# A 16-head attention with its product with values moved one pipeline step later and its step reordered on four engines

## The edit

The product with values of batch b-1 moves from the end of step b to the beginning of the next step, behind the scores; it is computed for the batch whose output projection stands in the same step. Its 16 matmuls no longer go in two pairs of column groups one after the other, but through all four groups in turn, after one wait for all four copies of the transposed probabilities. The steps are reordered: TensorE begins with the transpose of the normalised x, then scores, product with values, projections, first transposes, the addition of the negated maximum, second transposes, output projection, third and fourth transposes. ScalarE copies groups 0, 2 and 3 and VectorE group 1 (before: 0, 1, 3 and 2), and VectorE makes the masked keys and the next normalised x right after the maximum. The router's transposes go into another PSUM bank, and their logits follow one step later instead of two.

```diff
     ROUTE, LATE = EARLY + 2, HBATCH + 2
-    TRANSPOSE_STEPS = (ROUTE + 2, ROUTE + 3, ROUTE + 4, LATE + 1)
-    LOGITS_STEPS = tuple(t + 2 for t in TRANSPOSE_STEPS)
+    TRANSPOSE_STEPS = (ROUTE + 2, ROUTE + 3, ROUTE + 4, LATE + 2)
+    LOGITS_STEPS = tuple(t + 1 for t in TRANSPOSE_STEPS)
...
+                    if front:
+
+                        wait(act, s["xt_in_psum"], b + 2)
+                        wait(act, s["proj_in_psum"], b)
+                        nc.scalar.copy(xt[:, nxt, :], m.psum[:, 6, 0:S]).then_inc(s["xt_ready"], 1)
...
                     if tail:
...
                             nc.scalar.copy(ot[:, :], m.psum[:, 7, 0:S]).then_inc(s["ot_ready"], 1)
...
-                    if back:
-                        copy_group(b, 0)
-                        copy_group(b, 1)
-                    if middle:
-                        wait(act, s["shifted"], b + 1)
-                        wait(act, s["pt_in_psum"], (b - 1) * NG)
-                        nc.scalar.activation(e[:, par, :, :].rearrange("p (j h) k -> p j (h k)", h=HG),
-                                             m.psum[:, 0:NG, 0:HG * KC], ACT.Exp, scale=DK ** -0.5).then_inc(s["exp_ready"], 1)
+                    if middle:
+                        if isinstance(b, int) and b == 0:
+                            act.wait_ge(s["zeroed"], 1)
+                        wait(act, s["v_in_psum"], b + 1)
+                        if front:
+                            wait(act, s["proj_in_psum"], b + 2)
+                        wait(act, s["ot_in_psum"], b - 1)
+                        nc.scalar.copy(vpad[:, par, :, 0:DK], m.psum[0:KC, 6, 3 * S:4 * S].rearrange("p (h d) -> p h d", d=DK))\
+                            .then_inc(s["v_ready"], 1)
                     if front:
                         wait(act, s["proj_in_psum"], b + 2)
                         wait(act, s["scores_done"], b)
...
-                    if middle:
-                        if isinstance(b, int) and b == 0:
-                            act.wait_ge(s["zeroed"], 1)
-                        wait(act, s["v_in_psum"], b + 1)
-                        wait(act, s["ot_in_psum"], b - 1)
-                        nc.scalar.copy(vpad[:, par, :, 0:DK], m.psum[0:KC, 6, 3 * S:4 * S].rearrange("p (h d) -> p h d", d=DK))\
-                            .then_inc(s["v_ready"], 1)
...
+                    if back:
+                        copy_group(b, 0)
+                    if at in TRANSPOSE_STEPS:
+                        g = TRANSPOSE_STEPS.index(at)
+                        act.wait_ge(s["route_xt_in_psum"], g + 1)
+                        wait(act, s["route_logits"], g - 1)
+                        nc.scalar.copy(r.xts[:, g % 2 * GT:(g % 2 + 1) * GT], m.psum[:, 5, :]).then_inc(s["route_xts"], 1)
+                    if middle:
+                        wait(act, s["shifted"], b + 1)
+                        wait(act, s["pt_in_psum"], (b - 1) * NG)
+                        nc.scalar.activation(e[:, par, :, :].rearrange("p (j h) k -> p j (h k)", h=HG),
+                                             m.psum[:, 0:NG, 0:HG * KC], ACT.Exp, scale=DK ** -0.5).then_inc(s["exp_ready"], 1)
+                    if back:
+                        copy_group(b, 2)
                         copy_group(b, 3)
...
+                    if front:
+
+                        wait(dve, s["q_ready"], b + 2)
+                        wait(dve, s["v_ready"], b + 1)
+                        kin = m.psum[:, 6, 2 * S:2 * S + KC].unsqueeze(1).to_broadcast([D, HG, KC])
+                        mask = m.group_mask[:, :].unsqueeze(2).to_broadcast([D, HG, KC])
+                        nc.vector.scalar_tensor_tensor(ktm[:, nxt, :, :], kin, m.bias_columns[:, 1:2] if layer == 0 else 0.0,
+                                                       mask, ALU.add, ALU.mult).then_inc(s["k_ready"], 1)
+                    if ahead(b, front):
+                        wait(dve, s["xt_in_psum"], b + 1)
+                        nc.vector.tensor_scalar(xn[:, par, :], m.x[:, b + 2, :], m.rstd[:, bass.ds(b + 2, 1)],
+                                                m.shift[:, bass.ds(b + 2, 1)], ALU.mult, ALU.add).then_inc(s["xn_ready"], 1)
+                    if back:
+                        wait(dve, s["pt_in_psum"], (b - 1) * NG + 2)
+                        wait(dve, s["ot_in_psum"], b - 1)
+                        nc.vector.tensor_copy(pt[:, HG:2 * HG, :], m.psum[0:KC, 5, :].rearrange("p (h s) -> p h s", s=S)).then_inc(pt_read[1], 1)
...
-                    if back:
-                        wait(dve, s["pt_in_psum"], (b - 1) * NG + 3)
-                        wait(dve, s["ot_in_psum"], b - 1)
-                        nc.vector.tensor_copy(pt[:, 2 * HG:3 * HG, :], m.psum[0:KC, 4, :].rearrange("p (h s) -> p h s", s=S)).then_inc(pt_read[2], 1)
...
+                    if front:
+
+                        wait(pe, s["xn_ready"], b + 2)
+                        wait(pe, s["q_ready"], b + 1)
+                        wait(pe, s["k_ready"], b + 1)
+                        wait(pe, s["v_ready"], b)
+                        nc.tensor.transpose(m.psum[:, 6, 0:S], xn[:, nxt, :], m.ident[:, :]).then_inc(s["xt_in_psum"], 1)
...
-                    if front:
-
...
+                    if tail:
+
+                        wait(pe, s["v_ready"], b - 1)
+                        wait(pe, s["x_done"], b - 2)
+                        wait(pe, s["ot_ready"], b - 2)
+                        if at is not None and at - 1 == EXP:
+                            pe.wait_ge(s["route_exp_wanted"], 1)
+                        if at is not None and at - 1 == COUNT:
+                            pe.wait_ge(s["route_counts_read"], 2)
+                        for g in range(NG):
+                            wait(pe, pt_read[g], b - 1)
+                        for h in range(HG):
+                            for g in range(NG):
+                                col = (g * HG + h) * VPAD - h * DK
+                                lhs = vpad[:, par, :, :].rearrange("p h c -> p (h c)")[:, col:col + 32]
+                                last = nc.tensor.matmul(m.psum[32 * g:32 * g + 32, 7, 0:S], lhs, pt[:, g * HG + h, :],
+                                                        start=(h == 0), stop=(h == HG - 1), skip_group_check=True)
+                        last.then_inc(s["ot_in_psum"], 1)
...
+                    projections(b, par, nxt, front, middle)
+                    if back:
+                        transposes(b, nxt, 0)
+                    if middle:
+
+                        wait(pe, s["negmax_ready"], b + 1)
+                        for j in range(NG):
+                            nm = negmax[:, par, :]
+                            nm = nm.unsqueeze(1) if over_heads else nm[:, j * HG:(j + 1) * HG].unsqueeze(2)
+                            last = nc.tensor.matmul(m.psum[:, j, 0:HG * KC].rearrange("p (h k) -> p h k", k=KC), m.ident_bf[:, :],
+                                                    nm.to_broadcast([S, HG, KC]), start=False, stop=True, skip_group_check=True)
+                        last.then_inc(s["shifted"], 1)
+                    if back:
+                        transposes(b, nxt, 1)
                     if tail:
                         wait(pe, s["ot_ready"], b - 1)
...
                         nc.tensor.matmul(m.psum[:, 7, S:2 * S], ot[:, :], wo[:, :], start=True, stop=True).then_inc(s["y_done"], 1)
-                    if over_heads:
-                        projections(b, par, nxt, front, middle)
-                    if back:
-                        transposes(b, nxt, 0)
-                        transposes(b, nxt, 1)
...
-                    if not over_heads:
-                        projections(b, par, nxt, front, middle)
                     if back:
                         transposes(b, nxt, 2)
                         transposes(b, nxt, 3)
-
-
-                        wait(pe, s["v_ready"], b)
-                        wait(pe, s["x_done"], b - 1)
-                        wait(pe, s["ot_ready"], b - 1)
...
-                        for pair in ((0, 1), (2, 3)):
-                            for g in pair:
-                                wait(pe, pt_read[g], b)
-                            for h in range(HG):
-                                for g in pair:
-                                    col = (g * HG + h) * VPAD - h * DK
-                                    lhs = vpad[:, nxt, :, :].rearrange("p h c -> p (h c)")[:, col:col + 32]
-                                    last = nc.tensor.matmul(m.psum[32 * g:32 * g + 32, 7, 0:S], lhs, pt[:, g * HG + h, :],
-                                                            start=(h == 0), stop=(h == HG - 1), skip_group_check=True)
-                        last.then_inc(s["ot_in_psum"], 1)
...
```

More of the change, by code:

```diff
@@ L459, in step @@
                     at = b if routes and isinstance(b, int) else None
+                    if front:
+                        wait(act, s["xt_in_psum"], b + 2)
```

(36 more changed lines are left out.)

## The program it belongs to

```python
x = x + tanh(g_xattn[0]) * L0_xattn(layernorm(x), ctx, ctx, ...)
x = x + tanh(g_ffn[0]) * L0_ffn(...)      # 8 experts, the two best for each token
...
x = x + tanh(g_xattn[2]) * L2_xattn(layernorm(x), ctx, ctx, ...)
...

def L0_xattn(Q_in, K_in, V_in):           # 16 heads, d_k = 8
    Q, K, V = heads(Q_in @ Wq + bq), heads(K_in @ Wk + bk), heads(V_in @ Wv + bv)
    attn = softmax(einsum('bhqd,bhkd->bhqk', Q, K) / sqrt(8), axis=-1)
    return merge(einsum('bhqk,bhkd->bhqd', attn, V)) @ Wo + bo

def L2_xattn(Q_in, K_in, V_in):           # the same without biases, and
    attn = softmax(scores, axis=1)        # the softmax runs over the heads
```

## Where the time went without the edit

| what | value |
|---|---|
| time, median of 3 runs (range) | 1761.18 us (1757.01 to 1761.51) |
| profiled execution, its span | 1759.3 us |
| TensorE busy (matmuls) | 1473.2 us, 84% of the span |
| VectorE busy | 1079.0 us, 61% |
| ScalarE busy | 680.2 us, 39% |
| GpSimd busy | 782.6 us, 44% |
| first and last start of the product with values, layers 0 and 2 together | 42.7 and 924.0 us |
| mean granted TensorE clock, share of full speed | 0.929 |

### Its profile

How to read it: one execution, slowest core, us unless ns; L and a number is a source line. 1 busy time by engine, 2 the same in 40 slices (tenths; PEclk the granted TensorE clock), 3 DMA queues, 4 the chain that set the end, 5 groups by cost and what they waited for, 6 DMA issues and landing times. The chain is left out here.

```text
span 1759.3 us, 34139 instructions
## 1 busy us (share of the span) xinstructions
PE 1473.2 (84%) x10919; PEld 1174.5 (67%) x10919; DVE 1079.0 (61%) x2418; ACT 680.2 (39%) x1663; POOL 782.6 (44%) x1037
## 2 busy tenths in 40 slices
PE   4999884989666777888887887799999999968797
PEld 3778674989555455666663444678787778668784
DVE  4778961413398785777766888355565765445365
ACT  3557452322343323444442332254545444421111
POOL 2454582245384343344342333245454477506445
PEclk9999996999855897999998999699999999989899
DMA  7300004758210000000000000000000000077753
GB/s 191 156 1 1 6 29 141 205 176 263 57 33 7 1 1 1 0 0 0 0 1 1 0 0 0 1 1 0 0 1 1 1 19 14 17 229 211 246 171 89
DMA packets 96486, 100.03 MB, mean 57 GB/s; under 512 B 12149, under 2 KB 69677, under 8 KB 95726
## 3 DMA queue, kind: packets, MB, share of 16 engines
q1 hardware_dynamic: 62322, 69.60, 13.0%
q0 software_dynamic: 8192, 16.79, 3.3%
q10 hardware_dynamic: 25852, 12.09, 2.4%
HBM read 72.23 MB, written 26.21 MB: 56 GB/s over the span
## 5 line engine op out<-in xcount | busy, mean ns | idle before, releaser
L439 POOL TENSOR_TENSOR exp_scores<-exp_scores,softmax_recip 128x308 f32<-128x308 f32 x256 | 181.9, 742 | 233.0 <-DVE softmax_recip L609 232.8
L631 PE MATMUL psum<-identity,exp_scores 128*77 128x128 f32 x1024 | 154.9, 287 | 32.7 <-POOL exp_scores L439 29.8
L1203 PE MATMUL psum<-sorted_transposed_ffn,tile_weights_up_ffn 128*128 128x128 f32 x1280 | 165.3, 284 | 3.9 <-DVE sorted_transposed_ffn L1091 3.8
L1944 POOL TENSOR_TENSOR exp_scores_xattn<-exp_scores_xattn,softmax_recip_xattn 128x1640 f32<-128x1640 f32 x32 | 93.5, 2921 | 162.5 <-DVE softmax_recip_xattn L2117 162.5
L1203 PEld LDWEIGHTS psum<-sorted_transposed_ffn,tile_weights_up_ffn 128*128 128x128 f32 x1280 | 154.7, 198 | 11.2 <-DVE sorted_transposed_ffn L1091 11.0
L631 PEld LDWEIGHTS psum<-identity,exp_scores 128*77 128x77 f32 x1024 | 117.4, 152 | 58.9 <-POOL exp_scores L439 29.3
L454 ACT COPY probs_transposed<-psum 77x512 f32<-77x512 f32 x192 | 111.7, 584 | 113.7 <-PE psum L631 111.6
L977 POOL DMA_INDIRECT gathered_rows_ffn<-sorted_y,slot_ffn x96 | 90.6, 944 | 105.5 <-DMA sorted_y<-expert_rows_ffn 47.3
L719 PE MATMUL psum<-probs_transposed,v_padded 77*32 77x128 f32 x2048 | 129.5, 275 | 8.4 <-ACT probs_transposed L454 6.8
L1213 PE MATMUL psum<-expert_weights_down_ffn,hidden_ffn 128*128 x960 | 123.7, 280 | 3.5 <-issue 3.0
L966 POOL DMA_INDIRECT sorted_x<-xn_ffn,slot_ffn x64 | 61.3, 958 | 139.1 <-DVE slot_ffn L853 120.2
(11 more groups left out here) (367 smaller groups left out, 3415.3 us busy)
## 6 DMA issues: line engine op xcount, KB each, us to landing
tile_weights_up_ffn<-in_L_ffn_packed_dram SPq DMA_DIRECT2D x160, 256.0 KB, 3.2
sorted_rows_ffn<-sorted_x SPq DMA_DIRECT2D x80, 128.0 KB, 3.8
sorted_y<-expert_rows_ffn ACTq DMA_DIRECT2D x80, 128.0 KB
sorted_x<-zeros SPq DMA_DIRECT2D x4, 1280.0 KB, 13.4
x_residual<-in_x_dram SPq DMA_DIRECT2D x4, 512.0 KB, 11.0
expert_weights_down_ffn<-in_L_ffn_packed_dram SPq DMA_DIRECT2D x8, 256.0 KB, 15.3
sorted_x<-xn_ffn,slot_ffn POOLq DMA_INDIRECT x128, 2.2
gathered_rows_ffn<-sorted_y,slot_ffn POOLq DMA_INDIRECT x128, 2.8
```

The lines of the kernel that those rows point to most:

```text
L439: nc.gpsimd.tensor_tensor(e[:, par, heads, :], e[:, par, heads, :], rec.to_broadcast([S, HG, KC]), ALU.mult).then_inc(s["probs_ready"], 1)
L631: last = nc.tensor.transpose(m.psum[0:KC, 4 + g % 2, h * S:(h + 1) * S], e[:, nxt, g * HG + h, :], m.ident[:, :])
L1203: mm = nc.tensor.matmul(m.psum[:, 2 * (n % 2) + half, to:to + SUB], w[:, n % DEPTH, u, at:at + 128], xst[:, n % 2, u * SUB:(u + 1) * SUB], ...
L1944: nc.gpsimd.tensor_tensor(ev, ev, recip[:, par, :].unsqueeze(2).to_broadcast([S, H3, KV]), ALU.mult).then_inc(s["probs_ready"], 1)
```

## On the chip

The edit saved 3.8% of the run time.

| | before | after |
|---|---|---|
| time, median of 4 runs (range) | 1759.1 us (1756.59 to 1761.51) | 1691.89 us (1691.37 to 1692.82) |
| ratio to before, 95% interval | | 0.9615 (0.9598 to 0.9633) |
| span of the profiled execution | 1759.3 us | 1689.7 us |
| TensorE, VectorE busy | 1473.2 and 1079.0 us | 1406.0 and 1081.6 us |

What follows compares the result with a forecast made beforehand. The prediction took TensorE as the bound before and VectorE after. Gains of 37 us in layer 2 and 12 and 7 us in layer 0, together 56 us, gave 1705 us, with 1685 to 1738 us in 8 of 10 cases.

Steps and rivals of the forecast that it cites:

- the reason given for layer 2: In layer 2, TensorE sets the pace and the product with values, spanning 2.38 us, lies on its path.
- TensorE sets the pace in both attentions: Both attentions: TensorE, busy 85.59 of 92 us in layer 0 and 187.35 of 210 in layer 2, bounds the step.
- Four groups at a time take about 1.0 us; that is 0.9 us a step in layer 0, 1.3 in layer 2: Product with values: four column groups at once instead of two shorten it from 1.9 us (layer 0), 2.38 us (layer 2).
- The copies have long ended one step later: Later product in both attentions: part of TensorE's idle 0.5 us (layer 0) and 0.8 us (layer 2) a step goes.
- VectorE becomes the new bound, steps of about 5.9 and 6.5 us: Attentions after the change: VectorE, with 4.7 and 5.6 us of work a step and a serial loop, limits layers 0 and 2.
- The sum: Total gain of 56 us: layer 2 37 us, layer 0's plain steps 12 us, its routing steps 7 us.
- The way to the other side: Product stays 1.9 us without overlap beyond two groups; new order adds 0.3 us a step: 1780 us; slower given 0.07.

## Afterwards

### Why the direction and the size held, and the reason given for layer 2 did not

**Main cause.** Before, a closed loop across the engines set the 7.77 us step of layer 2: shift, exponential, copies of queries and values, masked keys, sums, reciprocal, GpSimd's products, second transposes, next shift. The change put copies and keys ahead of the exponential, which took 0.94 us out of the loop by the traces, and the second transposes behind the shift, 0.61 us. With only the copies, the keys and the next normalised x moved, in layer 2 alone and with the product with values untouched, the kernel took 1731.1 us instead of 1758.17 on the same chip and the step 6.79 us. That left TensorE as the bound, busy for 183.95 of 190 us, and only then was the rest worth something, the shorter product, its later place and TensorE's new order: 6.79 to 6.21 us. How these three share the 0.58 us was not tried, but for the interleaving, which has some 0.17 us of it (with the pairs put back, every second step of layer 2 grew by 0.33 us). The parts need one another for the whole gain. Four groups interleaved without the rest took 1761.45 us (no gain); interleaved and one step later, but in the old order, 1775.12 us; in the new order, but with the product at the end of its step, 1743.33 us; all together 1691.89 us.

**TensorE sets the pace in both attentions.** This step failed for layer 2, and for layer 0 it was not the whole reason. It was read from busy shares, 89% for TensorE and 71% for VectorE. But an engine that is seldom idle may be working in the shadow of a loop, and one that is idle for 29% of the time may be in the loop, where others work for it. Where the product was short and late but the order old, TensorE waited 1.28 to 1.49 us for the masked keys in each step of layer 2, and most steps stayed at 7.76 us. In layer 0 TensorE was busy for 93% of the time before, but a loop of the same length stood beside it: there neither the shorter, later product in the old order (6.87 us a step, as before, with TensorE waiting up to 1.0 us for the keys) nor the new order with the product at its end (about 7.1 us) gained anything, and both together gave 5.6 us. The moved copies and keys alone were not tried in layer 0.

**Four groups at a time take about 1.0 us; that is 0.9 us a step in layer 0, 1.3 in layer 2.** The length was right, 1.08 us, but it was not to be had by itself: interleaved at the old place the product waited 1.22 us for the last copy and ended when it had ended before. At the new place the interleaving was worth some 9 us in all: with the pairs put back there, the kernel took 1701.47 us.

**The copies have long ended one step later.** This held: the product became a short, uninterrupted block, where before the second pair waited in layer 2. Its other effect was not foreseen: at the end of the step the product holds up the next scores and with them the maximum, which waited 0.88 us with the product put back there.

**VectorE becomes the new bound, steps of about 5.9 and 6.5 us.** Half right. The steps became 5.6 and 6.21 us. With 0.33 us a step taken from VectorE's sums, layer 2's step fell by about 0.15 us; with 0.65 us taken in layer 0, its plain steps stayed as they were. So layer 2 stands at both bounds at once, VectorE's loop and TensorE's work, and layer 0's plain steps at TensorE's. The loop that was named for this bound (maximum, shift, exponential, sum) left out the copies, the keys and GpSimd's products, and it was expected as a bound only after the change, while it had set layer 2's step before.

**The sum.** 56 us were expected, 67 measured. Layer 2 gave 48 instead of 37 us (1.54 us a step, since the loop was shortened by more than the product), layer 0's plain steps 18 instead of 12. The routing steps gave 2.3 instead of 7 us, and 2.2 us were lost again between the two layers: the wrong terms partly cancelled, so that the sum came so near is in part luck. Why the routing steps gained so little is in their timeline (router's copy, second transposes, copy of group 1, normalisation for the router, sums):

```profile
126.16 0.58 ACT L498 COPY xt_ffn<-psum 128x512 f32<-128x512 f32 x1
...
126.84 0.63 PE L633 MATMUL psum<-identity,exp_scores 128*77 128x128 f32 x4 [0.51 <-issue]
...
127.51 0.69 DVE L553 COPY probs_transposed<-psum 77x512 f32<-77x512 f32 x1 [1.24 <-PE psum L633]
...
128.38 1.10 DVE L576 TENSOR_SCALAR xn_ffn<-x_residual,x_second_rstd,x_second_shift 128x128 f32<-128x128 f32 x4
...
129.40 1.43 DVE L608 TENSOR_REDUCE softmax_sum<-exp_scores 128x16 f32<-128x1232 f32 x1
```

VectorE's copy waits for the second transposes, and these wait for ScalarE to copy the router's transposes out of the same PSUM bank; then 1.1 us of the router's normalisation stand between that copy and the sums. All of it is in VectorE's loop, and the five steps from batch 15 to 20 take 7.0 to 7.6 us, against 6.9 to 7.5 before. With 0.65 us a step taken from the sums the 17 routing steps became 5.7 us shorter together, about half of it, so VectorE's loop sets part of their time. Later GpSimd, which issues the scatter, is busy for 39.52 of 52.75 us; the scatter ended 18.0 us earlier than before (258.9 instead of 276.9 us), less than the attention's 19.7 us.

**The way to the other side** that was named, no overlap of more than two column groups, did not come: the four overlap. A slower kernel did come in another way: with the product shorter and later but the old order kept, the wait for the keys held most steps at their old length, six steps of layer 2 ran in part at the lower clock, and the routing steps lost 4.0 us.

### What to carry to other kernels

In a software pipeline with a fixed order on each engine, follow the chain from one instruction to the same instruction of the next step, across engines and through each engine's order. Where an instruction waits for two branches, follow the one that ends last. If the chain closes without a gap, it is the step, whatever the busy shares say, and only what leaves the chain makes the step shorter. Work that the next step needs (here queries, values and keys) belongs ahead of the long operation of this step, not behind it; work that waits for the last copy of a step goes one step later; and a faster operation is worth its time only once neither its inputs nor the loop hold it up.

### What the runs showed of the hardware

- Products in different column groups, 32 columns each, overlap: the same 16 products took 1.08 us in turn over four groups, 1.54 us as two pairs without a wait between them, and 1.91 us as two pairs with one.
- Behind the scores, which use groups of 32 rows, the first weights of the product waited 0.42 us in almost every step of the kernel after, with no other engine to wait for by the profile. The Trainium skill ("TensorEngine Tiling (Array Packing)", section Tiling Modes) says that a change of tiling mode drains TensorE. The trace agrees, with 0.42 us from row to column groups and 0.20 us back to the full array.
- With the product short and one step later in the old order, TensorE idled 1.28 to 1.49 us ahead of the scores in each step of layer 2, and the granted clock fell to 0.83 to 0.85 in six of the 31 steps. With the product only interleaved at its old place, it idled 1.22 us ahead of the product in each step of the same 7.77 us, and the clock stayed at 1.00 from 700 to 910 us. Stretches nearly as long thus did not bring the clock down there; the cause was not isolated.
